# Cross attention of a decoder block: roundings and clips moved between ScalarE, VectorE and GpSimd, the output projection laid over two gaps, and the last tail on VectorE

**Profile.** The page is one execution under the profiler, slowest core; times in us unless marked ns, Lnnn a source line. Parts: engine busy times, 40 slices in busy tenths (PEclk is TensorE's granted clock), DMA queues, the critical chain, the costliest instruction groups (busy, mean ns, idle before and its releaser), DMA issues. The chain is left out here.

```text
span 3417.1 us, 45568 instructions
## 1 busy us (share of the span) xinstructions
PE 2942.9 (86%) x14128; PEld 2381.2 (70%) x14128; DVE 1893.3 (55%) x3147; ACT 1640.9 (48%) x2887; POOL 1435.6 (42%) x1104
## 2 busy tenths in 40 slices
PE   4888898887499999999499999939898898888883
PEld 3777777776388877888388888827676677677762
DVE  3665665665322112222356666538778778787782
ACT  2666666666311111111145455427656656666560
POOL 1676766677133333333134444310423433333334
PEclk9999999997699999999799999969999999999996
DMA  3343333333400111111237767665443444444441
GB/s 103 82 110 94 107 86 90 91 90 82 145 28 21 37 37 37 37 37 37 87 122 191 203 190 191 184 172 137 117 120 104 125 126 113 126 116 112 124 112 33
DMA packets 224671, 355.07 MB, mean 104 GB/s; under 512 B 27977, under 2 KB 96081, under 8 KB 224610
## 3 DMA queue, kind: packets, MB, share of 16 engines
q1 hardware_dynamic: 224610, 354.31, 36.7%
HBM read 194.82 MB, written 109.07 MB: 89 GB/s over the span
## 5 line engine op out<-in xcount | busy, mean ns | idle before, releaser
L461 POOL TENSOR_TENSOR a_pT_l<-a_pT,a_pT_h 128x512 fp32r<-128x512 f32 (+1 forms) x384 | 419.2, 1122 | 223.2 <-ACT a_pT_h L556 223.2
L1920 ACT ACTIVATE c_pT_h<-c_ps 128x512 fp32r<-128x512 f32 x512 | 304.0, 597 | 247.1 <-PE c_ps L2083 231.5
L1981 DVE TENSOR_TENSOR c_pT_l<-c_ps,c_pT_h 128x512 fp32r<-128x512 f32 x512 | 339.6, 682 | 78.5 <-ACT c_pT_h L1920 77.6
L965 ACT ACTIVATE m_g_f<-m_bank,m_b 128x512 f32<-128x512 f32 x128 | 88.0, 688 | 573.0 <-PE m_bank L134 573.0
L1001 DVE CAST m_g_h<-m_g_f 128x512 fp32r<-128x512 f32 x128 | 70.5, 556 | 516.6 <-ACT m_g_f L965 516.6
L1975 DVE TENSOR_REDUCE c_nmax<-c_ps 128x1 f32<-128x1024 f32 x260 | 315.6, 1214 | 54.6 <-PE c_ps L2076 54.6
L919 POOL TENSOR_TENSOR m_g_l<-m_g_f,m_g_h 128x512 fp32r<-128x512 f32 x128 | 165.9, 1298 | 395.9 <-DVE m_g_h L1001 395.9
L2083 PE MATMUL c_ps<-c_ident,c_pr 128*128 128x128 f32 x2048 | 314.5, 277 | 12.4 <-DVE c_oT L1993 8.9
L1910 ACT ACTIVATE c_pr<-c_ps,c_nmax 128x1024 f32<-128x1024 f32 x260 | 289.7, 1114 | 56.5 <-DVE c_nmax L1975 55.1
L2083 PEld LDWEIGHTS c_ps<-c_ident,c_pr 128*128 128x128 f32 x2048 | 257.1, 143 | 81.9 <-DVE c_oT L1993 10.5
L2092 PE MATMUL c_ps<-c_pT_l,c_VS 128*128 128x512 f32 x512 | 233.0, 455 | 93.4 <-DVE c_pT_l L1981 75.3
(11 more groups left out here) (238 smaller groups left out, 7406.8 us busy)
## 6 DMA issues: line engine op xcount, KB each, us to landing
c_KS<-k_halves SPq DMA_DIRECT2D x67, 512.0 KB
c_VS<-v_halves SPq DMA_DIRECT2D x66, 512.0 KB, 4.8
v_halves<-p_V SPq DMA_DIRECT2D x16, 2048.0 KB, 7.2
c_QS<-q_halves SPq DMA_DIRECT2D x67, 256.0 KB
c_KM<-k_halves SPq DMA_DIRECT2D x67, 256.0 KB
a_QS<-a_q_h SPq DMA_DIRECT2D x256, 64.0 KB, 2.0
a_KS<-a_k_h SPq DMA_DIRECT2D x256, 64.0 KB, 2.0
k_halves<-p_kT_h SPq DMA_DIRECT2D x32, 512.0 KB, 7.9
```

What stands on the lines that cost most here:

```text
L461: pool.tensor_tensor(pT_l[:, m % 2, piece(j)], pT[:, m % 2, piece(j)], pT_h[:, m % 2, piece(j)].bitcast(F32), ALU.subtract).then_inc(pl_re ...
L1920: act.activation(pT_h[:, (m * KT + k) % RING, :], bank[bank_of(n)], ACT.Copy).then_inc(ph_ready, 1)
L1981: dve.tensor_tensor(pT_l[:, slot, :], bank[bank_of(n)], pT_h[:, slot, :].bitcast(F32), ALU.subtract)\
```

**Timings so far.**

| | before |
|---|---|
| median of 3 runs | 3413.93 us (3410.53 to 3416.77) |
| the profiled execution's own time | 3418.98 us |
| its span | 3417.1 us |
| busy over the span: PE, DVE, ACT, POOL | 2942.9, 1893.3, 1640.9, 1435.6 us |
| busy in 2760 to 2880 us, of 120 us: PE, DVE, ACT, POOL | 105.42, 92.85, 75.39, 47.31 us |
| busy in 3360 to 3417 us, of 57 us: PE, DVE, ACT, POOL | 13.02, 12.78, 7.17, 29.85 us |
| cast of the weighed output, DVE (L1995), started at 3335.07 | 0.43 us |
| clip on POOL (L1883), mean of one | 1926 ns |
| drain of the quantised rows, DVE (L2025), median of one | 681 ns |

**Reference program.**

```python
    sim = jnp.einsum('bhid,bhjd->bhij', qn, kn)
    ...
    attn = jax.nn.softmax(sim.astype(jnp.float32), axis=-1).astype(sim.dtype)
    out = jnp.einsum('bhij,bhjd->bhid', attn, v)
    out = out.transpose(0, 2, 1, 3).reshape(b, nl, INNER)
    return out @ W_out + b_out
...
    x_norm = simple_rms_norm(x)
    absmax = jnp.max(jnp.abs(x), axis=-1, keepdims=True)     # in activation_quant(x_norm)
    scale = 127.0 / jnp.clip(absmax, EPS_ACT, None)
    q = jnp.clip(jnp.round(x * scale), -128.0, 127.0) / scale
    return jnp.einsum('bsd,od->bso', x_q, w_deq) + bias
...
x = _layernorm(x + _L0_xattn_ref(ctx_1024, x, ...), axis=-1)
x = _layernorm(x + _L0_ffn_ref(x, ...), axis=-1)
```

**Modification.** Rounding the weighed output to its high half (`i`) and draining the transposed quantised rows (`x`) go from VectorE to ScalarE. The rounding constant is no longer subtracted on GpSimd: there both bounds of the clip are taken with the constant still in, and ScalarE subtracts it as the bias of its drain. `late_scores` puts these two behind ScalarE's next probability tile. The projection's four row tiles stand at the steps (0,6), (0,7), (1,6), (1,7) instead of all around (0,6) to (1,0), and the stages after it move by up to one head. In the last tail alone, both normalisations and the quantising move from GpSimd to VectorE.

```diff
--- before.py
+++ after.py
@@ -1591,11 +1591,11 @@
 
         if tail:
 
-            for what, at, steps in (("y", (0, 6), BETWEEN), ("ymeasure", (1, 2), range(TT)), ("yaggregate", (1, 5), [0]),
-                                    ("x2", (1, 6), range(TT)), ("square", (2, 0), range(TT)), ("rms", (2, 5), [0]),
-                                    ("scale", (2, 7), range(TT)), ("absmax", (3, 1), range(TT)), ("step", (3, 5), [0]),
-                                    ("quantize", (3, 6), range(TT)), ("x", (4, 6), BETWEEN), ("z", (5, 6), BETWEEN),
-                                    ("zmeasure", (6, 2), range(TT)), ("zaggregate", (6, 5), [0]), ("out", (6, 6), range(TT))):
+            for what, at, steps in (("y", (0, 6), (0, 8, 1, 9)), ("ymeasure", (2, 2), range(TT)), ("yaggregate", (2, 5), [0]),
+                                    ("x2", (2, 6), range(TT)), ("square", (3, 0), range(TT)), ("rms", (3, 4), [0]),
+                                    ("scale", (3, 6), range(TT)), ("absmax", (4, 0), range(TT)), ("step", (4, 4), [0]),
+                                    ("quantize", (4, 5), range(TT)), ("x", (5, 6), BETWEEN), ("z", (6, 6), BETWEEN),
+                                    ("zmeasure", (7, 1), (0, 0, 1, 1)), ("zaggregate", (7, 3), [0]), ("out", (7, 5), BETWEEN)):
                 spread(what, at, steps)
         order = [("s", 0, t) for t in range(TT)] if opening else []
         for h in range(H2 if heads else 0):
@@ -1615,14 +1615,16 @@
         else:
             for at in sorted(stages):
                 order += stages[at]
-        fills, ring, second, shared = [], 0, {}, {}
+        fills, ring, second, shared, scores = [], 0, {}, {}, {}
         for what, m, k in order:
             if what == "s":
                 fills.append((f"s{m}.{k}", 2 * (k % 2)))
                 shared[f"s{m}.{k}"] = second.pop(2 * (k % 2) + 1, None)
+                scores[2 * (k % 2) + 1] = f"s{m}.{k}"
             elif what in ("y", "x", "z"):
                 fills.append((f"{what}{m}.{k}", m))
                 second[m] = f"{what}{m}.{k}"
+                shared[f"{what}{m}.{k}"] = scores.get(m)
             elif what in ("p", "i"):
                 fills.append((f"{what}{m}.{k}", 4 + ring % 3))
                 ring += 1
@@ -1644,15 +1646,21 @@
 
     def late_scores(order):
 
-        late, held = [], []
-        for item in order:
+        late, held, products = [], [], []
+        steps = [n for n, item in enumerate(order) if item[0] == "p"]
+        for n, item in enumerate(order):
             if item[0] == "s" and item[1]:
                 held.append(item)
+                continue
+            if item[0] in ("x", "i") and steps and n < steps[-1]:
+                products.append(item)
                 continue
             late.append(item)
             if item[0] == "p":
                 late += held
                 held = []
+                late += products
+                products = []
         return late
 
 
@@ -1691,6 +1699,7 @@
         mask_u8 = sb("mask_u8", [B, L], mybir.dt.uint8)
         mask = sb("mask", [B, L], F32R)
         minus_half = sb("minus_half", [P, TT])
+        minus_round = sb("minus_round", [P, 1])
         QS = sb("QS", [P, 2, 2, L], F32R)
         KS = sb("KS", [P, 2, KV], F32R)
 
@@ -1828,7 +1837,8 @@
 
         @block.gpsimd
         def _(pool):
-            pool.memset(minus_half[:, :], -0.5).then_inc(preset, 1)
+            pool.memset(minus_half[:, :], -0.5)
+            pool.memset(minus_round[:, :], -ROUND).then_inc(preset, 1)
             pool.wait_ge(preset, 1)
             pool.memset(KM[D2:P, :, :].bitcast(F32), 0.0).then_inc(preset, 1)
             pool.wait_ge(preset, 2)
@@ -1869,9 +1879,9 @@
                         pool.tensor_tensor(XB[:, m, :], XB[:, m, :], b_ffn[:, :], ALU.add).then_inc(xb3_ready, 1)
                     elif what == "zaggregate":
                         ln_z["power"](pool, j)
-                    elif what == "x2":
+                    elif what == "x2" and work is not final:
                         ln_y["apply"](pool, XB[:, m, :], XB[:, m, :], m, j, on_pool).then_inc(x2_ready, 1)
-                    elif what == "quantize":
+                    elif what == "quantize" and work is not final:
                         if m == 0:
                             pool.wait_ge(xs_ready, j * TT + TT)
                         pool.wait_ge(step, j * S + TT + 4 + m)
@@ -1880,8 +1890,8 @@
                             .then_inc(step, 1)
                         pool.wait_ge(step, j * S + TT + 5 + m)
                         pool.sem_inc(on_pool, 1)
-                        pool.tensor_scalar(XN[:, m, :], XN[:, m, :], -ROUND, 127.0, ALU.add, ALU.min).then_inc(q_ready, 1)
-                    elif what == "out":
+                        pool.tensor_scalar(XN[:, m, :], XN[:, m, :], ROUND + 127.0, ROUND - 128.0, ALU.min, ALU.max).then_inc(q_ready, 1)
+                    elif what == "out" and work is not final:
                         ln_z["apply"](pool, XB[:, m, :], XB[:, m, :], m, j, on_pool).then_inc(out_ready, 1)
 
             turn(0, first)
@@ -1898,6 +1908,7 @@
                 act.wait_ge(full[w_fills[f]], start[w_fills[f]] + f // 3 + 1)
                 act.activation(w_ffn[:, 0, f, :], bank[w_fills[f]], ACT.Copy).then_inc(w_high, 1)
             act.wait_ge(wo_split, FT)
+            act.wait_ge(preset, 4)
 
             def turn(i, work):
                 order, bank_of, count, shared = work
@@ -1922,6 +1933,13 @@
                         u = slice((m % 2) * D2, (m % 2 + 1) * D2)
                         act.wait_ge(pv_done, (head_count(i, m) + 1) * KT)
                         act.activation(o_low[u, :], ps[D2:P, 7, :], ACT.Copy).then_inc(olow_ready, 1)
+                    elif what == "i":
+                        f = m // 2
+                        act.wait_ge(free[bank_of(n)], count(n, i) + 1)
+                        act.activation(oT_h[:, f, :], oT[:, f, :], ACT.Copy).then_inc(oh_ready, 1)
+                    elif what == "x":
+                        act.wait_ge(full[bank_of(n)], count(n, i))
+                        act.activation(zT[:, m, :], bank[bank_of(n)], ACT.Identity, bias=minus_round[:, :]).then_inc(free[bank_of(n)], 1)
                     elif what == "square":
                         act.wait_ge(x2_ready, j * TT + m + 1)
                         if m:
@@ -1991,8 +2009,6 @@
                         dve.wait_ge(full[bank_of(n)], count(n, i))
                         dve.wait_ge(free[7], start[7] + head_count(i, m) + 2)
                         dve.tensor_tensor(oT[:, f, :], bank[bank_of(n)], oT[:, f, :], ALU.mult).then_inc(free[bank_of(n)], 1)
-                        dve.wait_ge(free[bank_of(n)], count(n, i) + 1)
-                        dve.tensor_copy(oT_h[:, f, :], oT[:, f, :]).then_inc(oh_ready, 1)
                     elif what == "y":
                         dve.wait_ge(full[bank_of(n)], count(n, i))
                         if m == 0:
@@ -2020,15 +2036,24 @@
                         dve.tensor_scalar(small[:, 3, :], small[:, 3, :], 127.0, None, ALU.mult).then_inc(step, 1)
 
                         dve.tensor_scalar(small[:, 4, :], small[:, 2, :], w_scale[:, 0:1], None, ALU.mult).then_inc(step, 1)
-                    elif what == "x":
-                        dve.wait_ge(full[bank_of(n)], count(n, i))
-                        dve.tensor_scalar(zT[:, m, :], bank[bank_of(n)], -128.0, None, ALU.max).then_inc(free[bank_of(n)], 1)
                     elif what == "z":
                         dve.wait_ge(full[bank_of(n)], count(n, i))
                         if m == 0:
                             dve.wait_ge(xb3_ready, j * TT + TT)
                         dve.scalar_tensor_tensor(out=XB[:, m, :], in0=bank[bank_of(n)], scalar=small[:, 4, m:m + 1],
                                                  in1=XB[:, m, :], op0=ALU.mult, op1=ALU.add).then_inc(free[bank_of(n)], 1)
+                    elif what == "x2" and work is final:
+                        ln_y["apply"](dve, XB[:, m, :], XB[:, m, :], m, j).then_inc(x2_ready, 1)
+                    elif what == "quantize" and work is final:
+                        if m == 0:
+                            dve.wait_ge(xs_ready, j * TT + TT)
+                            dve.wait_ge(step, j * S + TT + 4)
+                        dve.tensor_scalar(XN[:, m, :], XN[:, m, :], small[:, 3, m:m + 1], ROUND, ALU.mult, ALU.add)\
+                           .then_inc(step, 1)
+                        dve.wait_ge(step, j * S + TT + 5 + m)
+                        dve.tensor_scalar(XN[:, m, :], XN[:, m, :], ROUND + 127.0, ROUND - 128.0, ALU.min, ALU.max).then_inc(q_ready, 1)
+                    elif what == "out" and work is final:
+                        ln_z["apply"](dve, XB[:, m, :], XB[:, m, :], m, j).then_inc(out_ready, 1)
                     elif what == "zmeasure":
                         n = f"z{m}.0"
                         dve.wait_ge(free[bank_of(n)], count(n, i) + 1)
```

(2 more changed lines are left out.)

**After the run.** Faster: a run takes 0.74% less time than it did.

The changed kernel takes 3389.64 us (median of 4 runs, 3384.83 to 3393.23) against 3414.53 us for the kernel before on the same chip (4 runs): a ratio of 0.9926, 95% interval 0.9911 to 0.9942, or 24.9 us less. The profiled execution took 3393.23 us with a span of 3391.4 us, 25.7 us under the span before.

What follows compares the result with a forecast made beforehand. TensorE, nearly full in steady turns, waits most for VectorE's low half of the transposed probabilities; the last tail is a plain sum of latencies. Tail 18 plus turns 10 makes 28 us less: 3386 us, range 3364 to 3402.

Steps and rivals of the forecast that it cites:

- the last tail on VectorE: Last tail, where nothing else runs: a plain sum of latencies, 18 us less in all, held nearly sure.
- Normalisation and squares: Last tail: normalisation on VectorE leaves ScalarE's four squares, about 0.75 us each, setting the pace: 3.6 us, 5.4 less.
- Last normalisation: End of the last tail: the final normalisation goes from 8.25 to 2.2 us, 6.0 less.
- Rounding on ScalarE: Last tail: rounding the weighed output on ScalarE instead of VectorE costs 0.3 us on this path.
- Quantising: Last tail: 11.7 us becomes about 4.8, eight VectorE instructions of 0.54 and some handover: 6.9 less.
- Steady turns: Seven cross-attention turns of about 132 us each: net gain 1.5 us a turn, 10 us in all.
- relieving VectorE of 4.5 us of drains and casts: Steady turns: ScalarE takes these over; a third returns from TensorE's wait, about 1.5 us a turn.
- laying the projection over two gaps: Steady turns: projection in two pairs no longer leaves ScalarE 5.9 us without a probability tile; gains 1 us a turn.
- ScalarE's waits for VectorE's product: Steady turns: waiting in order before each rounding delays the next probability tile; costs about 1 us a turn.
- The way to the other side: Steady turns: store before projection drain and ScalarE's waits cost 5 us a turn, 35 us, giving 3431 us; slower 0.05.

**Why the prediction was right.**

The forecast was 3386 us (3364 to 3402), faster; 3389.64 us was measured, 24.9 us less than before where 28 were forecast.

**Main cause: the last tail on VectorE.** The forecast said that the last batch's tail lies bare at the end and that both normalisations and the quantising on VectorE instead of GpSimd give about 18 us there. That was right. In the trace the tail shrank from 82.8 to 63.3 us, 19.5 of the 25.7 us between the two spans, and the kernel before with only this part changed took 3392.2 us against 3416.64 us, with a tail of 62.5 us and turns as before. Nothing in that stretch hides these instructions, so shortening each from 0.7 to 2.1 us on GpSimd to 0.43 to 0.54 us on VectorE brought the end nearer, by the difference except where the next engine set the pace.

**Its terms.** Normalisation and squares: forecast 5.4, measured 5.3; ScalarE's squares, about 0.8 us apart, set the pace once the tiles came every 0.5. Last normalisation: forecast 6.0, measured 6.3. Rounding on ScalarE: forecast +0.3, measured +0.3 from the product to the projection drain (0.24 in the rounding itself). Quantising: forecast 6.9, measured 8.0; the term was too small because the eight instructions were priced at 0.54 us plus handovers, and took 0.48 and 0.43 with pairs 0.86 apart, 3.67 us in all. What I had not seen is that GpSimd would have got two thirds of this itself: with the tail left on GpSimd and the new form of the clip, quantising took 6.43 us instead of 11.67. The move to VectorE adds 2.8 to that.

**Steady turns: the sign right, the size too large, the shares wrong.** Forecast were 10 us in seven turns; they lost 6.0. The 1.5 us a turn were put together from 1.5 for relieving VectorE of 4.5 us of drains and casts, 1 for laying the projection over two gaps, and 1 lost to ScalarE's waits for VectorE's product. In the traces the first six turns fell from 133.15 to 131.0 us with the two gaps and nothing moved, to 132.97 with the moves and one gap, and to 132.45 with both. Turns at the same clock show the worth of each: 1.1 to 1.9 us for the gaps alone, and for the moves, forecast at 0.5 net, 0 to 0.3 us on top of the gaps. The gaps were priced too low and the moves too high. The step that failed is that a third of VectorE's relief comes back from TensorE's wait when ScalarE takes the work over. VectorE's busy time did fall with the moves (104.6 to 101.5 us a turn), but the chain goes through ScalarE first: VectorE's wait for the high half rose from 57.5 to 72.9 us in 800, and to 79.4 with the moves and one gap. The work was taken off one link of a chain and put on the link ahead of it.

**The granted clock, which the forecast had no term for.** In the trace of the changed kernel five of six turns have a mean granted clock of 0.96 or 0.97 and take 132.6 to 133.0 us; the sixth has 1.00 and takes 130.5. With the gaps alone the turns had 0.99 and 1.00 and took 130.5 to 131.2. That is why both moves on top of the gaps look like a loss of 1.5 us a turn, although at a clock of 1.00 the turns are equal. It is also in part an accident of which execution was traced: that of the gaps alone has the highest clock of its six, that of the changed kernel the lowest of its four, and the median times are 3389.3 and 3389.64 us. At the same clock the whole change gives 0.8 to 2.0 us a turn, which the forecast 1.5 meets; the clock took the rest.

**Why the total came so near.** The tail gave 1.5 us more than forecast and the seven turns 4 us less. That these partly cancel is luck.

**The way to the other side did not come about.** The forecast gave a small chance that the output's store, now nearer to the next projection drain, and ScalarE's new waits cost 5 us a turn. The store held nothing up: in the waits of the steady turns the drain waits only for TensorE (44.7 us for 24), as before (46.5). ScalarE's wait for the product came to 12.7 us over six turns.

**What stays open.** The times of the six kernels with the tail on VectorE lie between 3386 and 3392 us with intervals of about 0.2% to each side, so what the gaps and the moves are worth rests on single turns of a few traces, not on times; with the tail left on GpSimd the time fell by 11.6 us (4 to 16), of which the trace puts 6.4 in the tail. In the four traces with the rounding on ScalarE four or five of six turns fall below a clock of 0.99, in the four with it on VectorE at most three. Whether that repeats in other executions, and why it would, was not tried.

**What to carry to other kernels.**

In a pipelined kernel look at the last iteration first: what is hidden beside other work in all turns but one is bare there, and an engine choice that is free in the steady state is paid in full; here three operations on four tiles each, put on another engine, gave three quarters of the gain. In the steady state, taking work off the engine that TensorE waits for may bring little if the engine that takes it over is ahead of it in the same chain, as here: compare the wait of each link with the next before and after. And where turns are compared by one or two per cent, read the granted clock of each turn, and where the traced execution lies among all executions of its kernel, before crediting the edit.

**What the runs showed of the hardware that was not expected.**

**A clip on GpSimd costs by its form.** A tensor-scalar instruction on GpSimd over 128x512 float32 in SBUF took 1.92 us as an addition and a minimum, and 0.615 us as a minimum and a maximum, both with constants. It isn't only the reported length: in the last tail the next tile's first instruction started 2.90 us after the one before it with the first form (the four tiles took 11.67 us) and 1.60 us with the second (3362.33 to 3363.93). With a multiplication by a per-partition scalar and an addition it took 0.69 us, and as a subtraction and multiplication with two per-partition scalars 2.07 us. On VectorE the same four were 0.43 (both clips), 0.48 and 0.54 us. The Trainium skill, "GPSIMD Engine Reference", section "Engine selection", calls one-input work on GpSimd roughly line-rate. The trace agrees for two of these forms, at 1.4 times VectorE's time (0.61 and 0.69 us), and not for the other two, at 4.5 and 3.8 times. The Trainium skill, "VectorE: DVE Perf Modes", section "Mode 2×_2P", says that a float32 tensor-scalar from SBUF can use both read ports and run at double rate, which reading PSUM can't. The trace agrees in the order, not in a full factor of two: 0.43 to 0.54 us from SBUF, 0.68 us for the drain from PSUM.

**The same idle time takes the clock in one turn and not in the next.** In the changed kernel TensorE is busy 1.07 of 3 us at the same place of two turns (about 33 us in, where VectorE aggregates the statistics), and 9.1 of the 12 us that end there in both. After the first its granted clock is 0.50 of full speed, that is 1.2 GHz for 2.4, after the second it stays at 1.00. Windows of the changed kernel, columns as above:

```profile
2579.30:2582.30 3.00, 1.07 (x7) 0.75 (x6) 2.93 (x11) 1.80 (x3) 1.19 (x2) 1.00 0.05 8
2582.30:2585.30 3.00, 3.00 (x12) 2.51 (x11) 0.95 (x2) 1.65 (x4) 3.00 (x2) 0.50 0.83 257
2977.80:2980.80 3.00, 1.07 (x8) 0.78 (x7) 2.93 (x11) 1.80 (x3) 1.22 (x2) 1.00 0.08 14
2980.80:2983.80 3.00, 3.00 (x20) 2.55 (x19) 1.79 (x3) 1.68 (x4) 3.00 (x2) 1.00 0.88 242
```

With the two gaps and no moves the same place looks alike and the clock stays:

```profile
2580.30:2583.30 3.00, 1.07 (x7) 0.76 (x6) 2.93 (x11) 1.80 (x3) 1.03 (x1) 1.00 0.00 0
2583.30:2586.30 3.00, 3.00 (x19) 2.48 (x18) 1.79 (x4) 1.26 (x4) 2.78 (x2) 1.00 0.80 220
```

So an idle place alone doesn't say here whether the clock falls. The Trainium skill, "TensorE: Matmul & The Clock Gate", section "What's actually happening", says that the hardware's look at activity runs freely beside the program, so that one kernel can behave differently from run to run. The trace fits that, from turn to turn within one execution, at 2.1 to 2.5 us a turn, though it doesn't show that this is the reason. Part of the spread of one kernel's times goes with the clock too: of the 21 executions of the kernel before on one chip (3405.0 to 3429.28 us) the fastest has a mean clock of 0.949 and the slowest 0.939, and over all of them time and clock have a correlation of -0.7.
